# Two 16-head attentions: weights loaded a stage ahead, keys and values on both row halves, values made between turned tokens and queries

**Profiler page.** One profiled execution on the slowest core, in us unless ns is written; L12 is line 12 of the kernel. 1 busy time (PEld: TensorE's weight loads), 2 busy tenths in 40 slices (PEclk: granted clock), 3 DMA queues, 4 the chain that ended last, 5 costly groups with the idle time before them and its releaser, 6 DMA issues. The chain is left out here.

```text
span 1831.5 us, 27255 instructions
## 1 busy us (share of the span) xinstructions
PE 1639.4 (90%) x9970; PEld 1214.6 (66%) x9971; DVE 958.5 (52%) x1685; ACT 563.0 (31%) x1156; POOL 612.2 (33%) x464
## 2 busy tenths in 40 slices
PE   8899789799999999789988879999978739999995
PEld 5466567667888777557746644555546519999993
DVE  1599768746666655552366933323438762222224
ACT  3332244331111111323324544222115513333330
POOL 0045424205444444137722403333303212333320
PEclk9899889899999999989998999999979869999996
DMA  6100000130000000413330020000050050111114
GB/s 202 48 18 27 9 1 0 55 130 1 1 1 1 1 1 1 156 46 100 96 117 1 1 89 1 1 1 0 1 202 1 24 215 32 37 34 37 36 30 146
DMA packets 35960, 87.12 MB, mean 48 GB/s; under 512 B 5152, under 2 KB 22176, under 8 KB 33312
## 3 DMA queue, kind: packets, MB, share of 16 engines
q1 hardware_dynamic: 28384, 65.45, 10.1%
q0 software_dynamic: 7488, 20.46, 3.6%
HBM read 69.37 MB, written 16.52 MB: 47 GB/s over the span
## 5 line engine op out<-in xcount | busy, mean ns | idle before, releaser
L703 PE MATMUL a_staging<-a_xT,a_M 128*128 128x256 f32 x768 | 172.9, 386 | 8.2 <-DVE a_V L847 7.4
L703 PEld LDWEIGHTS a_staging<-a_xT,a_M 128*128 128x128 f32 x768 | 143.5, 193 | 36.3 <-DVE a_V L847 10.3
L896 POOL TENSOR_TENSOR a_rotated<-a_U,a_V 128x512 f32<-128x512 f32 x96 | 122.4, 1277 | 118.9 <-DVE a_V L847 118.9
L2869 PEld LDWEIGHTS f_up<-f_rows_t,f_w_static 128*128 128x128 f32 x1248 | 148.0, 195 | 1.9
L2869 PE MATMUL f_up<-f_rows_t,f_w_static 128*128 128x128 f32 x1248 | 148.1, 278 | 0.0
L2913 ACT ACTIVATE f_hidden<-f_up,f_w_static 128x128 f32<-128x128 f32 x312 | 88.9, 368 | 178.2 <-PE f_up L2869 178.2
L2880 PE MATMUL f_down<-f_w,f_hidden 128*128 x624 | 141.0, 379 | 0.0
L2880 PEld LDWEIGHTS f_down<-f_w,f_hidden 128*128 128x128 f32 x624 | 115.6, 190 | 14.1
L2941 DVE COPY f_rows_out<-f_down 128x256 f32<-128x256 f32 x39 | 16.6, 424 | 191.0 <-PE f_down L2880 191.0
L1215 POOL TENSOR_TENSOR a_S<-a_S,a_rc 128x1024 f32<-128x1024 f32 x32 | 60.2, 1902 | 156.0 <-DVE a_rc L1172 156.0
L2709 POOL DMA_INDIRECT f_results<-f_rows_out,f_result_at x39 | 63.1, 1619 | 125.7 <-DVE f_rows_out L2941 125.7
(11 more groups left out here) (382 smaller groups left out, 3620.5 us busy)
## 6 DMA issues: line engine op xcount, KB each, us to landing
f_w<-in_f_w SPq DMA_DIRECT2D x8, 1028.0 KB, 14.8
f_rows_back<-f_results SPq DMA_DIRECT2D x16, 512.0 KB, 8.3
f_w<-in_f_w SPq DMA_DIRECT2D x8, 1024.0 KB, 11.7
a_raw<-in_a_raw SPq DMA_DIRECT2D x8, 768.0 KB, 4.4
a_raw<-in_a_raw SPq DMA_DIRECT2D x8, 576.0 KB, 4.3
f_rows<-f_xn SPq DMA_DIRECT2D x8, 512.0 KB, 2.8
f_raw<-in_f_w SPq DMA_DIRECT2D x8, 384.0 KB, 3.2
f_w_expert<-in_f_we SPq DMA_DIRECT2D x1, 2816.0 KB, 10.4
```

The source lines that it names most:

```text
L703: ins = nc.tensor.matmul(self.STG[:, i % 2, ab * SQ:(ab + 1) * SQ], self.M[:, k, ab, ch * P:(ch + 1) * P], xT[:, b % 2, k, :], start=(k == ...
L896: nc.gpsimd.tensor_tensor(QR[:, ch], U[:, u], V[:, u], ALU.add).then_inc(r_done, 1)
L2869: ins = nc.tensor.matmul(PH[:, p, ch * P:(ch + 1) * P], WS[:, p, k * GELU_F + ch * P:k * GELU_F + (ch + 1) * P], XGT[:, p, k * P:(k + 1) * ...
```

**Timings so far.**

| | before |
|---|---|
| median of 3 runs | 1833.72 us (1830.7 to 1833.73) |
| profiled execution, own time | 1833.28 us |
| span of its profile | 1831.5 us |
| TensorE matmul busy | 1639.4 us, 90% |
| VectorE / ScalarE / GpSimd busy | 958.5 / 563.0 / 612.2 us |
| a2: last product of the stage before ends; weight load issued; landing | 947.5; 951.64; 3.8 us later |
| a2: first VectorE instruction; first instruction of the norm's statistics | 951.68; 952.63 |
| a2: turning of batch 0's tokens on TensorE | 1.11 us, from 966.59 |
| a2, window 985 to 1160: granted clock | 0.97 |
| a3: weight load issued | 1346.16 |

**Computes.**

```python
def _L2_xattn_ref(q, latent_kv, Wq, Wkv_expand, Wout):   # layer 3 is the same
    B, S, H, NH, L = (2, 256, 256, 16, 64)
    HD = H // NH
    qp = q @ Wq.T
    kv = latent_kv @ Wkv_expand.T                 # latent width 64 -> 512
    k, v = jnp.split(kv, 2, axis=-1)
    ...
    scores = jnp.einsum('bhqd,bhkd->bhqk', qh, kh) * inv_sqrt_d
    scores = jnp.where(causal, scores, jnp.finfo(scores.dtype).min)
    attn = jax.nn.softmax(scores, axis=-1)
    out = jnp.einsum('bhqk,bhkd->bhqd', attn, vh)
    return out.transpose(0, 2, 1, 3).reshape(b, sq, H) @ Wout.T
...
x = x + _L2_xattn_ref(_layernorm(x), ctx_512, ...)   # 16-head attention "a2"
x = x + _L2_ffn_ref(_layernorm(x), ...)              # low-rank feed-forward
x = x + _L3_xattn_ref(_layernorm(x), ctx_512, ...)   # 16-head attention "a3"
x = x + _L3_ffn_ref(_layernorm(x), ...)              # mixture with gelu
```

**Patch.** The weights get a buffer for the whole program: those of a2 and the parity table are loaded in the first stage, those of a3 in the block of the low-rank feed-forward. The key and value weights and the doubled context stand on both row halves (0 to 63 and 64 to 127), and a pair of products goes to the two halves. The values come in two parts, one between the turned tokens and the queries of batch 0, one behind those queries; both use the banks of the turned weights, and the first scores no longer wait for values. On VectorE the norm and batch 0's tokens go ahead of the three copies; ScalarE copies the turned tokens between the placing of the two key halves. A buffer of the low-rank stage moves onto another one's place.

```diff
--- before.py
+++ after.py
@@ -906,9 +906,9 @@
 
     SCALE = 0.25
 
-    def __init__(self, c, ctx, name, w, later=None):
+    def __init__(self, c, ctx, name, loaded, later=None):
         self.c, self.nc, self.name = c, c.nc, name
-        self.w_dram, self.later = w, later
+        self.loaded, self.later = loaded, later
         nc = c.nc
         sb = lambda n, s, d=F32: ctx.enter_context(nc.sbuf_tensor(f"{name}_{n}", s, d))
         ps = lambda n, s: ctx.enter_context(nc.psum_tensor(f"{name}_{n}", s, F32))
@@ -917,8 +917,7 @@
         self.STG = ps("staging", [P, 512])
         self.TR = ps("turned", [P, 2, 512])
         self.PY = ps("out", [P, 512])
-        self.W = sb("weights", [P, 1536])
-        self.par = sb("parity", [P, 2 + 32])
+        self.W, self.par = c.head_w, c.head_par
         self.idb, self.maskb = sb("ident16", [P, P], BF16), sb("mask16", [P, 4, L], BF16)
         self.xn, self.xT = sb("xn", [P, 2, 2, D]), sb("xT", [P, KC, SQ])
         self.QT = sb("queries", [P, 2, 2, SQ])
@@ -926,7 +925,7 @@
         self.S = sb("S", [P, 2, 2, H * L])
         self.mx, self.sm, self.rc = (sb(n, [P, 2, 2, H]) for n in ("mx", "sm", "rc"))
         self.PT, self.OT = sb("PT", [P, NPAIR, SQ]), sb("out_t", [P, 2, SQ])
-        self.w_loaded, self.masks_ready = sem("w_loaded"), sem("masks_ready")
+        self.w_loaded, self.masks_ready = c.head_loaded, sem("masks_ready")
         self.k_ready, self.k_placed = sem("k_ready"), sem("k_placed")
         self.v_ready, self.v_placed = sem("v_ready"), sem("v_placed")
         self.normed, self.x_filled, self.x_copied = sem("normed"), sem("x_filled"), sem("x_copied")
@@ -947,9 +946,9 @@
     def pe(self, pe):
         nc = self.nc
         wq = self.W[:, 0:512].rearrange("p (k n) -> p k n", k=2)
-        wk, wv = self.W[0:C, 512:768], self.W[0:C, 768:1024]
+        wk, wv = self.W[:, 512:768], self.W[:, 768:1024]
         wo = self.W[:, 1024:1536].rearrange("p (g n) -> p g n", g=2)
-        banks = (self.SC[:, 2, :], self.SC[:, 3, :], self.TR[:, 0, :], self.TR[:, 1, :])
+        halves = [slice(h * C, (h + 1) * C) for h in range(2)]
 
         def turn_x(b, p):
             pe.wait_ge(self.normed, 2 * b + 2)
@@ -961,18 +960,23 @@
                                               self.xn[:, p, t, k * P:(k + 1) * P], self.c.ident[:])
             ins.then_inc(self.x_filled, 1)
 
-        def keys_and_values():
-            pe.wait_ge(self.w_loaded, 32)
-            for g in range(2):
-                ins = nc.tensor.matmul(self.SC[:, g, :], wk[:, g * P:(g + 1) * P],
-                                       self.c.ctxT[0:C].rearrange("p b l -> p (b l)"), start=True, stop=True)
+        def keys():
+            pe.wait_ge(self.w_loaded, self.loaded)
+            for g, rows in enumerate(halves):
+                ins = nc.tensor.matmul(self.SC[:, g, :], wk[rows, g * P:(g + 1) * P],
+                                       self.c.ctxT[rows].rearrange("p b l -> p (b l)"), start=True, stop=True)
             ins.then_inc(self.k_ready, 1)
+
+        def values_of(i):
+
             pe.wait_ge(self.masks_ready, 3)
-            for i in range(4):
-                for h in range(2):
-                    ins = nc.tensor.matmul(banks[i][:, h * D:(h + 1) * D], self.ctx2[:, 2 * i + h, :], wv,
-                                           start=True, stop=True)
-                ins.then_inc(self.v_ready, 1)
+            if i:
+                pe.wait_ge(self.v_placed, 2)
+            for n in range(2):
+                for h, rows in enumerate(halves):
+                    ins = nc.tensor.matmul(self.TR[:, h, n * D:(n + 1) * D], self.ctx2[rows, 4 * i + 2 * n + h, :],
+                                           wv[rows, :], start=True, stop=True)
+            ins.then_inc(self.v_ready, 1)
 
         def queries(b):
             pe.wait_ge(self.x_copied, b + 1)
@@ -986,7 +990,6 @@
             pe.wait_ge(self.q_copied, b + 1)
             if b == 0:
                 pe.wait_ge(self.k_placed, 4)
-                pe.wait_ge(self.v_placed, 2)
             else:
                 pe.wait_ge(self.shifted, 2 * b)
             for r in range(4):
@@ -1039,9 +1042,11 @@
             ins.then_inc(self.out_ready, 1)
 
         self.c.wait_loads(pe)
-        keys_and_values()
+        keys()
         turn_x(0, 0)
+        values_of(0)
         queries(0)
+        values_of(1)
         scores(0, 0)
         turn_x(1, 1)
         queries(1)
@@ -1062,14 +1067,13 @@
     def act(self, act, norm):
         nc = self.nc
 
-        def place_keys():
-            act.wait_ge(self.w_loaded, 32)
+        def place_keys(g):
+            act.wait_ge(self.w_loaded, self.loaded)
             act.wait_ge(self.k_ready, 1)
-            for g in range(2):
-                src = self.SC[:, g, :].rearrange("p (b l) -> p b l", b=NB)
-                for a in range(2):
-                    nc.scalar.activation(self.BK[:, :, g, a, :], src, ACT.Copy, scale=self.par[:, a:a + 1]
-                                         ).then_inc(self.k_placed, 1)
+            src = self.SC[:, g, :].rearrange("p (b l) -> p b l", b=NB)
+            for a in range(2):
+                nc.scalar.activation(self.BK[:, :, g, a, :], src, ACT.Copy, scale=self.par[:, a:a + 1]
+                                     ).then_inc(self.k_placed, 1)
 
         def copy_x(b):
             act.wait_ge(self.x_filled, b + 1)
@@ -1107,8 +1111,9 @@
                                  ).then_inc(self.o_copied, 1)
 
         norm.scalar(act)
-        place_keys()
+        place_keys(0)
         copy_x(0)
+        place_keys(1)
         copy_q(0, 0)
         copy_x(1)
         copy_q(1, 1)
@@ -1141,13 +1145,13 @@
                 v.tensor_scalar(self.xn[:, p, t, :], c.X[:, 2 * b + t, :], c.mean[:, 2 * b + t:2 * b + t + 1],
                                 c.rstd[:, 2 * b + t:2 * b + t + 1], ALU.subtract, ALU.mult).then_inc(self.normed, 1)
 
-        def place_values():
-            dve.wait_ge(self.w_loaded, 32)
-            for i in range(4):
-                dve.wait_ge(self.v_ready, i + 1)
-                v.tensor_tensor(self.BV[:, 2 * i:2 * i + 2].rearrange("p b j n -> p (b j) n"),
-                                banks[i].rearrange("p (j n) -> p j n", n=32),
-                                self.par[:, None, 2:34].to_broadcast([P, 16, 32]), ALU.mult
+        def place_values(i):
+            dve.wait_ge(self.w_loaded, self.loaded)
+            dve.wait_ge(self.v_ready, i + 1)
+            for h in range(2):
+                v.tensor_tensor(self.BV[:, 4 * i + h:4 * i + h + 3:2],
+                                self.TR[:, h, :].rearrange("p (b j n) -> p b j n", b=2, n=32),
+                                self.par[:, None, None, 2:34].to_broadcast([P, 2, NPAIR, 32]), ALU.mult
                                 ).then_inc(self.v_placed, 1)
 
         def greatest(b, p, t):
@@ -1181,14 +1185,15 @@
             ins.then_inc(self.added, 1)
 
         c.wait_loads(dve)
+        norm.vector(dve)
+        normalize(0, 0)
+        v.tensor_copy(self.ctx2[:].rearrange("p b (a l) -> p b a l", a=2),
+                      c.ctxT[:, :, None, :].to_broadcast([P, NB, 2, L])).then_inc(self.masks_ready, 1)
         v.tensor_copy(self.idb[:], c.ident[:]).then_inc(self.masks_ready, 1)
         v.tensor_copy(self.maskb[:], c.causal[:, None, :].to_broadcast([P, 4, L])).then_inc(self.masks_ready, 1)
-        v.tensor_copy(self.ctx2[:].rearrange("p b (a l) -> p b a l", a=2),
-                      c.ctxT[0:C, :, None, :].to_broadcast([C, NB, 2, L])).then_inc(self.masks_ready, 1)
-        norm.vector(dve)
-        normalize(0, 0)
         normalize(1, 1)
-        place_values()
+        place_values(0)
+        place_values(1)
         for b in range(NB):
             p = b % 2
             greatest(b, p, 0)
@@ -1216,14 +1221,12 @@
                                              ).then_inc(self.divided, 1)
 
     def sync(self, sp):
-        sp.dma_start(self.W[:], self.w_dram).then_inc(self.w_loaded, 16)
-        sp.dma_start(self.par[:], self.c.d["head_parity"]).then_inc(self.w_loaded, 16)
         if self.later:
             self.later(sp)
 
     def run(self, norm):
         nc = self.nc
-        with nc.sbuf_tensor(f"{self.name}_ctx2", [C, NB, 2 * L], F32) as self.ctx2, nc.Block() as block:
+        with nc.sbuf_tensor(f"{self.name}_ctx2", [P, NB, 2 * L], F32) as self.ctx2, nc.Block() as block:
             block.tensor(self.pe)
             block.scalar(lambda act: self.act(act, norm))
             block.vector(lambda dve: self.dve(dve, norm))
@@ -2146,7 +2149,7 @@
         self.BG, self.BU = sb("base_gate", [P, self.BASE_RING, TB]), sb("base_up", [P, self.BASE_RING, TB])
         self.HB, self.HBS = sb("base_h", [P, self.HIDDEN_RING, TB]), sb("base_s", [P, 2, TB])
         self.GG, self.UU, self.SG, self.HE = (sb(n, [P, 2, TB]) for n in ("eg", "eu", "es", "eh"))
-        self.TA = sb("ta", [P, 2, TB])
+        self.TA = self.LOW[:, 0]
```

(13 more changed lines are left out.)

**Effect.** The kernel now needs 1.4% less time.

The changed kernel takes 1805.95 us (median; 1805.04 to 1806.16), the one before 1832.21 us in the same comparison (1825.53 to 1833.73). The ratio is 0.9861 with a 95% interval of 0.9845 to 0.9877: 26 us or 1.4% faster. The profiled execution took 1805.82 us, its span is 1804.0 us after 1831.5.

The account below looks back on a forecast made before the run. The prediction took the serial head of each 16-head attention as the bound, with normalized tokens bounding its start after the change. Scores 10 us sooner in each of two heads, 20 us off 1833.7, gave 1813 us, range 1803 to 1821.

Parts of the forecast that it names:

- The load ahead: Both 16-head attention heads: loading weights earlier takes the load off the serial path, where TensorE waited until 956.08 in the first.
- Tokens bound the start: Head start: normalized tokens now set the start; first pair ready near 954.4, some 0.95 us earlier, keys made in the wait.
- Row halves overlap: Key and value products: two halves run together, each half of the values about 1.8 us instead of 3.62.
- the clock's term: First attention: earlier scores and second queries may still run at half clock, returning 2 to 4 us of the gain.
- the early start: Both heads: TensorE starts before the clock's fall is complete; if full speed holds, 3 to 4 us more in each.
- Hidden loads: First stage and low-rank layer: the added weight loads should be hidden behind other work; no size given.

**Why the prediction was right, and which term was too small.**

The prediction, 1813 us with a range of 1803 to 1821, named the right direction and the right place; the kernel takes 1805.95 us. It put the gain at some 20 us; it is 26.

- *The main cause.* In the kernel before, TensorE ran at half its clock (0.50 granted, 1.2 GHz) for 20.5 us at the head of the first 16-head attention and 27.3 us at that of the second. 10.5 us of each were key and value products on one row half, back to back, and full speed came only behind the turned tokens and queries that follow them, which use all rows; in the second attention not even the first batch's queries were enough, and it came with those of the second batch. In the changed kernel pairs on both halves come first, and the half clock lasts 6.8 us in each. How much this alone is worth was measured without shortening the chain: with the same key and value products over all 128 rows, zeros in the added weights, the kernel before fell from 1830.48 to 1816.80 us; with four unused products on all rows in the wait for the weights, from 1831.31 to 1815.15 us. So 14 to 16 us are to be had by the clock alone. In the changed kernel, putting all key and value products back on one half cost 7.9 us (1813.85), overlap and clock together. These and the parts below overlap and don't add up to the 26.
- *The load ahead.* The prediction took it off the path, and that was right, but it is a small part: alone it gave 6.7 us (1824.57 after 1831.31), and put back in the changed kernel it cost 3.5 us (1809.50). With the load ahead alone the values and queries of both heads still ran at half clock although TensorE started over 4 us sooner and, in the first attention, was busy for 21.81 of the 23.89 us at half clock.
- *Tokens bound the start.* Right: the first pair of normalized tokens lets TensorE turn them 2.9 us after the block's start, where 2.8 was worked out, and the keys are made in that time.
- *Row halves overlap.* Right: four key records take 2.08 us instead of 3.75 at the same half clock, 1.8 times as fast. The Trainium skill ("TensorEngine Tiling (Array Packing)", section "Theoretical Speedup") gives up to 2 for a contraction of 64; the trace agrees with 1.8. The prediction drew the overlap from 32-row products of 128 columns at full speed beside a key product of 512 columns at half clock, which are not like for like; brought to the same columns and clock, an estimate from its own rows, it is still 37 ns against 117. The first values took 2.08 us where 1.8 was forecast.
- *The step that failed: the clock's term.* The prediction charged 2 to 4 us for earlier scores at half clock, kept the queries at 3.8 us and the second values at 1.8, and left a gain of 3 to 4 us in each head as a chance, if the early start caught the clock before its fall. In the first attention the keys already ran at half clock (0.50 from 950.95 to 957.78), so nothing was caught. In the second they did run before the fall (1.13 us), but TensorE then waited for the tokens, and the clock fell in that wait, so the early start gained nothing there either. What was missed is that the clock would come back within the head: the queries took 2.37 us (3.46 in the second attention) and the second values 1.13 us, so that from the turned tokens to the first scores it took 6.4 us in the first attention where 8.5 were forecast. And the second attention's first scores and second queries went back to full speed, which made the way from the first scores to the first turned weights 11.6 us instead of 15.1. The heads themselves gave 11.9 and 10.7 us where 10 each were forecast, and that last stretch another 3.5 us in the second attention, where nothing was forecast, and lost nothing in the first, where 2 to 4 us were to be lost: 26.1 us together.
- *Hidden loads.* Right: the added loads lie in stages that keep their lengths within 1 to 2 us, and 26.1 of the 27.5 us between the two profiles' spans lie in the heads.

That a busy TensorE stayed slow could be read from the trace before: the window from 952.4 to 973 has TensorE busy for 15.54 of 20.60 us at a granted clock of 0.50. The prediction took the average of 0.64 over a window that held the fall, and did not ask why a busy engine stayed slow. That the time lies inside the range is partly luck: the range reached that far down for a clock held up by the early start, 3 to 4 us more in each head, and what came instead was a clock that fell all the same and returned sooner.

**What to carry to other kernels.**

Where a trace shows TensorE busy and yet at a granted clock of 0.50, look at how many rows its products use before shortening the chain: here the same products over all rows, the added ones zeros, were worth 14 us, three quarters of what pairs on both halves gave alone (18 us). Putting the key and value products on both halves, or products on all rows ahead of or between them, shortened the half clock in every kernel tried: to 3.4 to 10.2 us, from 20.5 and 27.3. An earlier load ahead of products on one half gave 6.7 us, no more than the wait that it took out (over 4 us in each head). All of this is from the two heads of one program, with fp32 products.

**What the runs showed of the hardware.**

That a busy TensorE stays at half clock was not expected. In the kernel before and in that with the load ahead alone, products on one row half ran back to back for about 10 us in each of four heads and the granted clock stayed at 0.50 or fell to it, 1.2 GHz; full speed came behind turned tokens and queries, 16 to 25 us after the first key product. In two of the four heads it came 5.5 and 6.3 us after products on all rows had begun, in the other two 14.7 and 14.9 us after, with the scores, on 32 rows at a time, and two batches' queries in between. In the changed kernel's first attention, where pairs on both halves came first, it came after 6.5 us, and with zeros in the added rows inside the keys or the first values. At full speed, products on one half for 5.4 us did not lower it: 1.98, 1.89 and 1.89 us, at the durations of 2.4 GHz. The Trainium skill ("TensorE: Matmul & The Clock Gate", section "What's actually happening") says that the gate follows how busy TensorE has been recently; here, with the load ahead alone, the engine was busy for 21.81 of 23.89 us and the granted clock stayed at 0.50, which that section does not lead one to expect, and the measurement decides. Whether the rows count or something that goes with them, and why the times to full speed differ between heads, stays open: each is read from one profiled execution, and the executions of the kernel before lay between 1825.53 and 1834.76 us.
